# Five semaphore waits taken off GpSimd's block-diagonal keys in a decoder-layer kernel

## The chip, the core and the metric

The kernel runs on one core of a Trainium2 chip. The metric is the device time of one execution in microseconds (us). A time of before is the median of three runs of the same program; the trace comes from one more profiled execution.

## What is computed

One decoder layer on 16 sequences of 128 tokens with 256 features, in three parts with a layer norm behind each. Cut to what matters here:

```python
# 1: attention without softmax
x = _layernorm(x + (q * cumsum(k * v) * denom) @ Wo.T)
# 2: attention of 32 query heads of size 8 on a context with 8 key/value heads
scores = jnp.einsum('bkgsd,bktd->bkgst', qh, kh) / scale
weights = jax.nn.softmax(scores, axis=-1)
x = _layernorm(x + jnp.einsum('bkgst,bktd->bkgsd', weights, vh))
# 3: feed-forward net on values rounded in blocks of 32 to 8 bits
h = mx_layernorm(bf16_round(x), ln_w, ln_b)
h = mx_gelu(mx_linear(h, W1, b1))
x = _layernorm(x + bf16_round(bf16_round(x) + mx_linear(h, W2, b2)))
```

## The kernel before, in words

The 16 sequences are worked on as eight pairs, p = 0 to 7, two sequences b = 0, 1 each. Tokens lie on the 128 partitions. The order of the instructions is written out by hand for each of the five engines: a head, then a `step` that is run four times (t = 5 to 8), then a tail. In one step the stages of several pairs are interleaved: in step t, pair t-2 begins its part 2, pair t-3 ends it, pair t-4 does the first half of its feed-forward net and pair t-5 the second. So the step t = 5 deals with the keys of pair 3, and the step t = 8 with those of pair 6. Each engine runs its own list in order, and engines are tied by counting semaphores only.

Part 2 is what the change touches. All engines take part in it:

- GpSimd (POOL). `keys_rounded` (lines 543 and 546) splits the keys of a pair into a high and a low part, `k3r`. `keys(p, b, u)` (line 562) multiplies them with a mask, so that the four key heads of the half u lie on a block diagonal in `kbd`. Four such products belong to a pair, each 96 partitions x 512. `kbd` has one buffer for each b and u, so a product of pair p may be written only when TensorE has done with pair p-1: that is what the wait on `s_sbm` (scores less maximum) is for. `weight3` (line 600) and `shift3` (line 606) belong to the feed-forward net of pair p-2: weight and shift of its layer norm. In the step they stand before and after the first key product:

```python
weight3(p[4]); keys(p[2], 0, 0); shift3(p[4]); keys(p[2], 0, 1)
split_xt_high(p[0]); ffn_out(p[5]); residual3(p[5]); split_xt_low(p[0])
```

- TensorE (PE). `scores_a` (line 2149) makes scores only to find their maxima. `maxT` (line 2161) transposes the maxima, `scores_b` (line 2183) makes scores less the maximum, `weigh` (line 2196) the weighted values, `values_back` (line 2204) transposes these. `x1T` (line 2133) transposes the queries. `ffn_up`, `ffn_down`, `h_T` (line 2219) and `g_T` belong to the feed-forward net. In the step PE's order after the last scores of b = 0 is: `x1T`, `maxT(p[3], 1)`, `ffn_down(p[5], 0)`, `values_back`, `x1T`, `ffn_down(p[5], 1)`, `scores_a` x2, `scores_b` x2, `out_proj`, `scores_b` x2, `scores_a(p[2], 0, 2)`, `h_T(p[4])`.
- VectorE (DVE). `maxima` (line 1350) reduces scores. When the eight of one b are there, `max_high` (line 1357, a CAST to bf16) and `max_low` (line 1361, the rest) write them into `mx`; `max_low` counts `s_ml` up. `q_times_sum` (line 1321) follows, and then `quantise_h` (first line 1438), which needs the result of `shift3`. The last of its seven instructions (line 1451, `hq`) releases `h_T`.
- ScalarE (ACT) copies the transposed maxima (`maxT`, line 876), then the values (line 892), the queries (line 859), the feed-forward result (`y2_copy`, line 943), and takes the exponentials (line 888). `hT_copy` is line 898.

The wait on `s_ml` in `keys` asks for 2p, that is for `max_low` of both sequences of pair p-1. No data of `keys` depends on it: `kbd` is neither read nor written by `max_low`. The wait on `s_kbd` for 5 is met when the product before it, by the same engine, is done.

Of the kernel before, what the change touches and what calls it, by code (L numbers as in the profile page):

```python
# [45 lines left out]
def decoder_kernel(nc: bass.Bass, x, xt, ctx3, ctxv, wkv, wq, wo, ln_wb, w1, bias, w2, tri, ident, diag, out):  # L46
# [17 lines left out]
    with ExitStack() as ctx:  # L64
# [6 lines left out]
        def sem(name):  # L71
            return ctx.enter_context(nc.semaphore(name))
# [177 lines left out]
        s_kbd = sem("keys_on_diagonal")  # L250
# [6 lines left out]
        s_ml = sem("max_low")  # L257
# [49 lines left out]
        LAST = NP - 1  # L307
# [35 lines left out]
        def later(p):  # L343

            return p > 0
# [123 lines left out]
        def _(pool):  # L469
# [80 lines left out]
            def keys(p, b, u):  # L550

                if not later(p) and b == 0 and u == 0:
                    pool.wait_ge(s_w["diag"], 16)
                if u == 0:
                    pool.wait_ge(s_k3r, 2 * p + 2)
                if later(p) and u == 0:
                    pool.wait_ge(s_sbm, 16 * (p - 1) + 8 * (b + 1))
                if p == 1 and b == 0 and u == 1:
                    pool.wait_ge(s_kbd, 5)
                if 3 <= p < LAST and b == 0 and u == 0:  # L560
                    pool.wait_ge(s_ml, 2 * p)
                gp.tensor_tensor(  # L562
                    kbd[0:MR, b, u, :, :],
                    k3r[:, b, u, :].bitcast(F32).unsqueeze(1).to_broadcast([MR, KU, P]),
                    diag_sb[0:MR, :].unsqueeze(2).to_broadcast([MR, KU, P]), ALU.mult).then_inc(s_kbd, 1)
# [56 lines left out]
            def head():  # L622
                keys_rounded(0)
                keys(0, 0, 0)
                split_xt_high(1)
                split_xt_low(1)
                keys(0, 0, 1)
                var_eps(0, mv1, ve1, s_mv1, s_ve1, 0)
                rstd(0, ve1, rs1, s_ve1, s_rs1, 0)
                var_eps(0, mv1, ve1, s_mv1, s_ve1, 1)  # L630
                keys(0, 1, 0)
                keys(0, 1, 1)
                rstd(0, ve1, rs1, s_ve1, s_rs1, 1)
# [2155 lines left out]
```

## Time and profile before

| | us |
|---|---|
| median of 3 runs | 299.63 (299.15 to 299.79) |
| the profiled execution, its time | 299.79 |
| its span, first to last instruction | 298.0 |
| PE busy | 274.5 (92%) |
| DVE busy | 255.2 (86%) |
| ACT busy | 226.3 (76%) |
| POOL busy | 177.9 (60%) |

The span is what the trace shows; 1.8 us lie around it. A busy PE is not one at its peak, since matmuls are pipelined. An engine's busy time also holds the time in which an instruction has been begun and stands still, and that matters in this case: of two instructions of one form one is often two to three times as long as the other. The chain that ended last is made of PE (36%), DVE (32%), instruction issue (11%), ACT (8%), POOL (5%) and DMA (5%) in turn: no engine bounds the whole, and the waits between them have to be read one by one.

### The profile page before, as it was taken

What the parts mean: (1) busy time and instruction counts of PE and PEld (TensorE: products, weight loads), DVE (VectorE), ACT (ScalarE), POOL (GpSimd) and SP (SyncE); (2) the same over time, 40 slices, a digit from 0 to 9 for tenths busy, and PEclk for the clock granted to TensorE, in tenths of its full rate; (3) what the DMA queues carried; (4) which work ended last, traced back from release to release, by engine and by line L of the source; (5) the groups of instructions that cost most, each with busy time, mean ns of one, the idle gap of its engine ahead of it and who ended that gap; (6) DMA issues with size and microseconds to landing.
All of it is one profiled execution on the core that took longest, in us unless ns stands there. A gap on an engine that the chain in (4) does not pass through costs nothing.

```text
span 298.0 us, 5342 instructions
## 1 busy us (share of the span) xinstructions
PE 274.5 (92%) x1640; PEld 164.5 (55%) x1640; DVE 255.2 (86%) x678; ACT 226.3 (76%) x386; POOL 177.9 (60%) x253
## 2 busy tenths in 40 slices
PE   7989998999978999999989999999697999998797
PEld 3866864676354755655555645674344453643453
DVE  3389999996899799979998899979986999699963
ACT  4481876398977779977997799889977999977442
POOL 2826673576747777866786867676766451551142
PEclk9999999999999999999999999999959999999999
DMA  7940120020030001030013001200010000010002
GB/s 248 341 126 10 37 100 0 14 64 4 1 112 0 4 2 32 2 121 0 0 33 115 4 2 31 81 8 0 7 44 4 0 3 0 2 36 0 18 20 73
DMA packets 11053, 12.68 MB, mean 43 GB/s; under 512 B 3216, under 2 KB 8336, under 8 KB 10768
## 3 DMA queue, kind: packets, MB, share of 16 engines
q1 hardware_dynamic: 10592, 11.55, 12.2%
q10 hardware_dynamic: 432, 0.79, 0.8%
q8 instruction: 13, 0.21, 0.3%
q14 instruction: 16, 0.13, 0.2%
HBM read 9.84 MB, written 2.10 MB: 40 GB/s over the span
## 4 chain that ended last, share of the span: by engine, by line
PE 36%; DVE 32%; issue 11%; ACT 8%; POOL 5%; DMA 5%; SPq 1%; POOLq 0%; DVEq 0%; ACTq 0%
PE bank L2149 7%; PE bank L2183 6%; DVE nm L1350 4%; DMA x_all<-in_w 3%; DVE st L1305 3%; PE bank L2196 3%; DMA xt_sb<-in_xt 2%; PE bank L2237 2%; DVE gz L1494 2%; DVE gq L1451 2%; PE bank L2034 2%; PE bank L2070 2%; POOL h_sb L606 2%; PE bank L2109 2%; DVE gz L1447 2%
## 5 line engine op out<-in xcount | busy, mean ns | idle before, releaser
L1350 DVE TENSOR_REDUCE nm<-bank 128x4 f32<-128x512 f32 x128 | 83.9, 678 | 3.2 <-PE bank L2149 2.8
L888 ACT ACTIVATE p_sb<-bank 128x512 f32<-128x512 f32 x128 | 71.7, 598 | 15.6 <-PE bank L2183 14.6
L2149 PE MATMUL bank<-kbd,xT 96*128 96x512 f32 x128 | 57.6, 471 | 5.2 <-ACT xT L859 3.0
L2183 PE MATMUL bank<-xT,kbd 104*128 104x512 f32 x128 | 53.5, 452 | 1.1 <-ACT p_sb L888 0.9
L562 POOL TENSOR_TENSOR kbd<-k3r,diag_sb 96x512 fp32r<-96x512 f32 x32 | 33.8, 1064 | 20.8 <-PE bank L2183 17.0
L2149 PEld LDWEIGHTS bank<-kbd,xT 96*128 96x128 f32 x128 | 24.2, 193 | 27.7 <-DVE nm L1350 18.7
L2196 PE MATMUL bank<-p_sb,va_sb 128*32 128x512 f32 x256 | 33.8, 612 | 1.0 <-ACT p_sb L888 0.9
L507 POOL TENSOR_SCALAR ve<-mv 128x2 f32<-128x2 f32 (+1 forms) x36 | 9.4, 262 | 40.0 <-DVE mv L1311 38.9
L2183 PEld LDWEIGHTS bank<-xT,kbd 104*128 104x128 f32 x128 | 24.4, 194 | 11.6 <-ACT p_sb L888 7.4
L512 POOL TENSOR_TENSOR rs<-ve,nhalf 128x2 f32<-128x2 f32 (+1 forms) x36 | 25.6, 712 | 4.0
L2070 PE MATMUL bank<-wkv_r,xt_r 128*128 128x512 f32 x84 | 24.8, 411 | 1.2 <-DVE r_sb L1328 1.2
L859 ACT ACTIVATE xT<-bank 96x512 fp32r<-96x512 f32 x32 | 18.6, 589 | 6.0 <-PE bank L2133 5.8
L902 ACT ACTIVATE y_sb<-bank 128x512 bf16<-128x512 f32 x32 | 19.1, 596 | 5.1 <-PE bank L2237 4.7
L912 ACT ACTIVATE gT<-bank 128x1024 bf16<-128x1024 bf16 x16 | 16.3, 1019 | 5.0 <-PE bank L2249 5.0
L1305 DVE BATCH_NORM_STATS2 st<-r_sb 128x6 f32<-128x256 f32 x48 | 19.2, 414 | 0.4
L2237 PE MATMUL bank<-w1T,hT 128*128 128x512 bf16 x64 | 19.1, 379 | 0.0
L2034 PE MATMUL bank<-zero_b 128*128 128x512 bf16 x80 | 19.1, 379 | 0.0
L2133 PEld LDWEIGHTS bank<-idr,x 128*96 128x96 f32 x128 | 14.3, 164 | 7.6 <-issue 5.3
L612 POOL TENSOR_TENSOR s_sb<-y_sb,xb_all 128x512 bf16<-128x512 bf16 x7 | 8.3, 1184 | 16.9 <-ACT y_sb L943 16.9
L2070 PEld LDWEIGHTS bank<-wkv_r,xt_r 128*128 128x128 f32 x84 | 15.1, 189 | 4.5 <-issue 1.6
L2133 PE MATMUL bank<-idr,x 128*96 128x128 f32 x128 | 17.0, 258 | 0.5 <-ACT x L824 0.5
L908 ACT ACTIVATE g_sb<-y_sb 128x1024 bf16<-128x1024 bf16 x16 | 16.9, 1056 | 0.3
(135 smaller groups left out, 622.4 us busy)
## 6 DMA issues: line engine op xcount, KB each, us to landing
xt_sb<-in_xt SPq DMA_DIRECT2D x8, 256.0 KB, 3.1
x_sb<-in_x SPq DMA_DIRECT2D x8, 256.0 KB, 3.1
out_dram<-o_sb SPq DMA_DIRECT2D x7, 256.0 KB, 2.2
k_sb<-in_ctx SPq DMA_DIRECT2D x8, 192.0 KB, 2.8
w_raw<-in_w SPq DMA_DIRECT2D x1, 1024.0 KB, 6.9
x_all<-in_w SPq DMA_DIRECT2D x1, 1024.0 KB, 9.4
p_sb<-in_wkv ACTq DMA_DIRECT2D x2, 256.0 KB, 3.9
cv_sb<-in_ctxv SPq DMA_DIRECT2D x8, 64.0 KB, 2.3
```

The source lines that it names most:

```text
L512: gp.tensor_tensor(rs[:, part(b)], ve[:, part(b)], nhalf[:, part(b)], ALU.pow).then_inc(rs_ready, batches(b))
L562: gp.tensor_tensor(kbd[0:MR, b, u, :, :], k3r[:, b, u, :].bitcast(F32).unsqueeze(1).to_broadcast([MR, KU, P]), diag_sb[0:MR, :].unsqueeze( ...
L888: sc.activation(p_sb[:, k, :], bankB[k % 2][:, :], ACT.Exp, scale=SCORE_SCALE).then_inc(s_ex, 1)
L1305: ve.bn_stats(st[:, b, :], rows).then_inc(st_ready, 1)
L1350: ve.tensor_reduce(nm[:, b, u, g, :], bankA[(2 + k + 11 * b) % 2][:, :].rearrange("p (k t) -> p k t", k=KU), AX.X, ALU.max, negate=True).t ...
L2034: mm(bankB[0][:, :], zero_b[:, 0:P], zero_b[:, :], start=True, stop=True)
L2070: last = mm(bankP[b][:, :], xt_r[:, a, c, b, :], wkv_r[:, w, c, :], start=c == 0 and n == 0, stop=c == KC - 1 and n == len(PARTS) - 1)
L2133: last = mm(bk[0:MR, g * P:(g + 1) * P], x3[:, b, u, g, :, :].rearrange("p a r -> p (a r)"), idr[:, :], start=True, stop=True)
L2149: mm(bankA[(2 + k + 11 * b) % 2][:, :], xT[0:MR, b, u, g, :], kbd[0:MR, b, u, :, :].rearrange("r k t -> r (k t)"), start=True, stop=True). ...
L2183: mm(bankB[k % 2][:, :], kbd[0:MR + 2 * KU, b, u, kk, :], xT[0:MR + 2 * KU, b, u, :, :].rearrange("r g s -> r (g s)"), start=True, stop=Tr ...
L2196: last = mm(value_bank(p, b)[VW * k:VW * (k + 1), :], va_sb[:, at0:at0 + VW], p_sb[:, u * KU + k, :], start=u == 0, stop=u == U - 1, tile_ ...
L2237: last = mm(bk[:, :], hT[:, c, b, :], w1T[:, c, cols], start=False, stop=c == KC - 1)
```

## The change

Two conditions with their waits are taken out of `keys`, and nothing else:

```diff
                 if later(p) and u == 0:
                     pool.wait_ge(s_sbm, 16 * (p - 1) + 8 * (b + 1))
-                if p == 1 and b == 0 and u == 1:
-                    pool.wait_ge(s_kbd, 5)
-                if 3 <= p < LAST and b == 0 and u == 0:
-                    pool.wait_ge(s_ml, 2 * p)
                 gp.tensor_tensor(
```

Five instructions lose a wait: `keys(1, 0, 1)` the one on the product before it, and `keys(p, 0, 0)` for p = 3, 4, 5 and 6 the one on `max_low`. No instruction is added, removed or moved. On POOL, around the first key product of pair 3 in the first of the four steps, there stands before (each row: number, line, operation, out<-in, shape, the semaphores waited for; `h_sb` is written by `weight3` and `shift3`):

```order
87 L512 TENSOR_TENSOR rs<-ve,nhalf 128x2 [waits var_eps3]
88 L600 TENSOR_TENSOR h_sb<-h_sb,lnwb_sb 128x512 [waits h_normalised]
89 L562 TENSOR_TENSOR kbd<-k3r,diag_sb 96x512 [waits max_low,scores_less_max,ctx_rounded]
90 L606 TENSOR_TENSOR h_sb<-h_sb,lnwb_sb 128x512 [waits h_weighted]
91 L562 TENSOR_TENSOR kbd<-k3r,diag_sb 96x512
```

and of the changed kernel, whose lines from there on are four lower:

```order
87 L512 TENSOR_TENSOR rs<-ve,nhalf 128x2 [waits var_eps3]
88 L596 TENSOR_TENSOR h_sb<-h_sb,lnwb_sb 128x512 [waits h_normalised]
89 L558 TENSOR_TENSOR kbd<-k3r,diag_sb 96x512 [waits scores_less_max,ctx_rounded]
90 L602 TENSOR_TENSOR h_sb<-h_sb,lnwb_sb 128x512 [waits h_weighted]
91 L558 TENSOR_TENSOR kbd<-k3r,diag_sb 96x512
```

All rows stand where they stood; `max_low` is gone from row 89, and the same in the three steps that follow.

## Rows read from the trace of the kernel before

**Rows 1.** Stretches: length, busy PE, PE weight loads, DVE, ACT, POOL; granted PE clock, DMA.

```profile
131.37:162.82 31.45, 29.54 (x184) 18.28 (x180) 28.74 (x75) 26.95 (x48) 23.25 (x31) 1.00 0.13 38
215.00:222.00 7.00, 6.33 (x22) 3.50 (x25) 6.92 (x15) 6.18 (x13) 5.14 (x7) 0.54 0.16 47
```

**Rows 2.** Chain of waits, 96 to 166 us: start us, us, what.

```profile
162.35 0.31 DVE mx L1361
...
162.83 0.13 POOL kbd L562
```

**Rows 3.** Waits of the whole span: us in total, times, longest.

```profile
POOL kbd L562 <- DVE mx L1361: 3.4, 4, 0.9
```

**Rows 4.** Timeline of POOL in the second step: start us, us, engine, line, operation.

```profile
128.92 1.59 POOL L600 TENSOR_TENSOR h_sb<-h_sb,lnwb_sb 128x512 f32<-128x512 f32 x1 [0.92 <-DVE h_sb L1388]
131.36 1.04 POOL L562 TENSOR_TENSOR kbd<-k3r,diag_sb 96x512 fp32r<-96x512 f32 x1 [0.85 <-DVE mx L1361]
132.36 1.28 POOL L606 TENSOR_TENSOR h_sb<-h_sb,lnwb_sb 128x512 bf16<-128x512 f32 x1
...
135.75 1.19 POOL L612 TENSOR_TENSOR s_sb<-y_sb,xb_all 128x512 bf16<-128x512 bf16 x1 [0.53 <-ACT y_sb L943]
```

**Rows 5.** Timeline of DVE in the same stretch.

```profile
130.61 0.24 DVE L1357 CAST mx<-nm 128x32 bf16<-128x32 f32 x1
130.89 0.30 DVE L1361 TENSOR_TENSOR mx<-nm,mx 128x32 bf16<-128x32 f32 x1
131.99 0.69 DVE L1321 TENSOR_TENSOR vh_sb<-bank,q_sb 128x512 f32<-128x512 f32 x1 [0.79 <-ACT q_sb L868]
133.68 0.69 DVE L1438 TENSOR_REDUCE am<-h_sb 128x16 f32<-128x512 bf16 x1 [1.00 <-POOL h_sb L606]
...
135.96 1.13 DVE L1449 TENSOR_SCALAR z<-z 128x512 bf16<-128x512 int16 x1
```

**Rows 6.** Timeline of DVE and POOL at three meetings of the two.

```profile
53.49 1.04 POOL L562 TENSOR_TENSOR kbd<-k3r,diag_sb 96x512 fp32r<-96x512 f32 x1
54.28 0.35 DVE L1357 CAST mx<-nm 128x32 bf16<-128x32 f32 x1
...
80.70 1.26 POOL L546 TENSOR_TENSOR k3r<-k_sb,k3r 32x512 fp32r<-32x512 f32 x1
...
81.17 0.95 DVE L1361 TENSOR_TENSOR mx<-nm,mx 128x32 bf16<-128x32 f32 x1
...
105.61 1.15 POOL L619 TENSOR_TENSOR r_sb<-x_all,s_sb 128x512 f32<-128x512 f32 x1
106.15 0.89 DVE L1451 TENSOR_TENSOR hq<-z,sc 128x512 bf16<-128x512 bf16 x1
106.72 1.46 POOL L534 TENSOR_TENSOR xt_r<-xt_sb,xt_r 128x512 fp32r<-128x512 f32 x1
```

**Rows 7.** Timeline of PE and ACT in the second step.

```profile
131.89 0.22 PE L2161 MATMUL bank<-idb,mx 128*72 128x128 bf16 x1
...
137.75 0.51 PE L2149 MATMUL bank<-kbd,xT 96*128 96x512 f32 x1 [0.41 <-DVE nm L1350]
138.57 0.40 PE L2219 MATMUL bank<-idb,hq 128*128 128x128 bf16 x4 [0.31 <-DVE hq L1451]
...
139.06 0.60 ACT L898 ACTIVATE hT<-bank 128x512 bf16<-128x512 bf16 x1 [0.95 <-PE bank L2219]
```

**Rows 8.** Timeline of POOL and PE in the fourth step, the same instructions.

```profile
194.29 1.04 POOL L562 TENSOR_TENSOR kbd<-k3r,diag_sb 96x512 fp32r<-96x512 f32 x1 [0.86 <-DVE mx L1361]
...
200.10 0.40 PE L2149 MATMUL bank<-kbd,xT 96*128 96x512 f32 x1
200.44 0.40 PE L2219 MATMUL bank<-idb,hq 128*128 128x128 bf16 x4
```

**Rows 9.** Timeline of DVE and POOL in the head, `wz` are weights.

```profile
40.70 3.58 DVE L1292 TENSOR_TENSOR wz<-w_raw,win 128x512 int16<-128x512 f32 x3
40.74 2.99 POOL L562 TENSOR_TENSOR kbd<-k3r,diag_sb 96x512 fp32r<-96x512 f32 x2 [0.40 <-PE bank L2183]
```

## The prediction

> **What bounds the kernel now.** I read the busy times first. In a step of 31.45 us PE is busy for 29.54, DVE for 28.74 and ACT for 26.95 [rows 1]: nobody has much room, and none is full. So the chain of waits comes next. In the third step it runs from DVE's `max_low` (`mx`, line 1361) into POOL's first key product (`kbd`) [rows 2]; `shift3` (line 606) is next on POOL, and DVE waits for that. The sum of waits prices the link that the change cuts: POOL stands 3.4 us in four waits for `max_low`, 0.85 each [rows 3]. The timelines of one step show what surrounds it. POOL ends `weight3` at 130.51, waits, makes the key product from 131.36, then `shift3` to 133.64 [rows 4]; DVE's `quantise_h` starts at 133.68 after standing 1.00 us for it [rows 5]. PE's transpose of the maxima, `maxT`, comes at 131.89 [rows 7]. The steps repeat to a few hundredths of a us at a distance of 31.46, so I work through the second (p = 4) and carry it over, except where the fourth differs.
>
> At first sight the four waits cost 0.85 us each on a chain that counts, and the change gives back up to 3.4 us. The point to check is what the earlier product collides with.
>
> **The condition that is left.** The other wait of `keys(4, 0, 0)`, for the last `scores_b` of the pair before, does not replace the removed one: the idle time before the product is put down to `max_low`, in rows 4 and 8, and a wait for two semaphores is put down to the one that came last. How long before it the scores were there the rows do not say; PE's list puts them ahead of `weigh`, `x1T` and `maxT`, which starts at 131.89 [rows 7]. The product will start at about 130.47, as `weight3` ends.
>
> **Who waits for whom at the SBUF.** DVE's `max_high` (the CAST) starts at 130.61 and `max_low` at 130.89 [rows 5]. With the wait both ran while POOL was idle. Without it POOL's product runs from 130.47 to 131.51, 0.14 us ahead of the CAST. What happens then is seen elsewhere. A CAST of this form that starts at 54.28, while a key product runs until 54.53, takes 0.35 us instead of 0.24 and ends 0.10 after the product. A `max_low` that starts at 81.17, while POOL's line 546 runs until 81.96, takes 0.95 us instead of 0.30 and ends 0.16 after it [rows 6]. So either instruction stands until the POOL instruction is done. When two POOL instructions follow each other without a pause, DVE gets its turn between them: `hq` waits for line 619 (to 106.76), ends at 107.04, and the POOL instruction issued at 106.72 is the one that stands, 1.46 us long [rows 6]. The other way round POOL gets its turn between two of DVE: in the head three `wz` products took 3.58 us beside two key products of 2.99 us in all, each in turn [rows 9].
>
> By the Trainium skill (SBUF — State Buffer, section Who interferes with whom) VectorE and GpSimd share one port pair as an exclusive lock for a whole instruction, and a cast or an operation with two SBUF inputs needs it. The three meetings of rows 6 agree: a loser stands to the end and is not just slowed. Were both only slowed, as by a shared bandwidth, `max_low` would be late by tenths and the time would stay at 299.6.
>
> **Parts of the sum, second step.** (1) The product runs 130.47 to 131.51. (2) The CAST is let in behind it and ends at 131.51 + 0.10 = 131.61. (3) `shift3` has been issued at 131.47 and takes its turn at once when the CAST is done, since `max_low` is issued only 0.04 us after the CAST's end (130.85 to 130.89 in rows 5). It ends about 1.27 after its issue, at 132.74, where it ended at 133.64. (4) `max_low` stands behind `shift3` and ends at 132.74 + 0.16 = 132.90 instead of 131.19: **1.71 us later**. (5) `q_times_sum`, next on DVE, starts at 132.94 instead of 131.99 and ends at 133.63. (6) So `quantise_h` starts at 133.66 instead of 133.68. The gain of `shift3`, 0.90 us, is gone: the DVE wait for POOL has become a wait behind `max_low`.
>
> Queued behind `max_low` is also PE. `maxT` at 131.89 [rows 7] has its weights loaded just before, at about 131.83; now 0.07 behind the new end of `max_low`, at 132.97: 1.14 us later. (The other 0.57 is room: PE was busy with `x1T` then.) Behind it in PE's list stand `ffn_down`, `values_back` (through ACT, which copies the maxima first) and `x1T`, then the scores. The timeline shows no idle mark on PE from `maxT` to the second pair of `scores_b`, so I let the 1.14 us pass through to there, and through ACT's `y2_copy` and exponentials too. Then it meets room. `scores_a(4, 0, 2)` at 137.75 had stood 0.41 us for DVE, and `h_T` at 138.57 another 0.31 us for `hq` [rows 7]. How much room that is, the fourth step tells, where both follow without a pause: `scores_a` 5.81 us and `h_T` 6.15 us after the key product [rows 8], against 6.39 and 7.21 here (from 131.36 [rows 4]). The room is 0.58 at the one and 1.06 at the other, and DVE, which took it, will be early: POOL's `ffn_out` (line 612, at 135.75 [rows 4]) comes 1.14 us later too, so that DVE's line 1449, 1.13 us long at 135.96 because it stood behind it [rows 5], is done before it. `h_T` is then 1.14 - 1.06 = **0.08 us** late. `hT_copy` on ACT started at 139.06 after 0.95 idle [rows 7]: ACT was free at 138.11, now at 139.25, so the copy is up to 0.19 late, and a part of that is caught up behind it. I take 0.05 us for each of the first three steps, with 0 and 0.4 as bounds (0.4 if `hq` stands behind two of POOL's instructions as it does now): 0.15 us.
>
> **Fourth step** (p = 6). Here, as just seen, there is no room at all [rows 8]; POOL has one instruction less in this step (there is no pair left for `split_xt_high`), and `hq` does not hold `h_T` up. The 1.14 us stays, less 0.1 or so that PE regains further on where it waits for DVE. Behind it comes DVE's `residual1`, which waits for PE; after that DVE is full (6.92 of 7.00 us at 215 to 222 [rows 1]) and hands the delay on to the tail. I take 1.0 us, bounds 0 (the tail has cover that I do not see) and 1.2.
>
> **Head** (`keys(1, 0, 1)`). The removed wait left 0.08 us between two products. DVE's second `wz` was let in there, and it would be let in without the pause, as `hq` was [rows 6]. Then nothing changes: 0. If the pause was what let it in, the second `wz` ends one product later and the third is free earlier: +0.15 [rows 9]. I take 0.
>
> **Sum.** 0.15 + 1.0 + 0 = 1.15 us on the profiled execution's 299.79, 300.94. This execution was 0.16 above the median of 299.63, so the forecast is **300.8**.
>
> **Rivals.** *The early product pays (faster).* If `max_low`, not `shift3`, gets in when the CAST is done, it ends at about 131.61 + 0.30 = 131.91 and PE's `maxT` is only 0.14 late. `shift3` ends near 132.9, `quantise_h` is 0.7 early, DVE's line 1449 slips in ahead of `ffn_out`, and `hq` comes over 1 us earlier. PE then gains its two idle times, 0.41 + 0.31 = 0.72 [rows 7], less 0.14: 0.6 us a step, 1.8 in three, nothing in the fourth: 299.63 - 1.8 = 297.8. It decides at the 0.04 us between CAST and `max_low`. Against it: in the head each engine's waiting instruction got in as soon as the other's was done [rows 9], and `shift3` would have been waiting since 131.47, `max_low` not yet. The same result would come if the CAST did not need the port. The skill (VectorE: DVE Perf Modes, section Mode 2×_2P) ties the use of both ports to one source and an output in SBUF with even outer dimensions, and rows 6 show this CAST standing. Chance 0.16.
>
> *Room absorbs it all.* The fourth step's delay is taken up in the tail, where POOL and DVE wait for each other, or `maxT` is less late than I think: within 299.3 to 300.2. Chance 0.18.
>
> *More is lost.* `shift3` follows the key product without letting the CAST in; then `max_low` stands behind three POOL instructions, another 1.2 us, of which no step can take up anything: 3 x 1.2 + 2.3 = 5.9, 305.5. Or the three steps pay 0.4 each: 302.0. Or the gap on PE brings the granted clock down in one more stretch: it was 0.54 at 215 to 222 [rows 1], which is near the lower level, and such a stretch of 7 us on a full PE could cost 3 us. Chance together 0.14, most of it near 302.
>
> **How the numbers follow.** The main case has 0.52. A difference under 0.2% (0.6 us) is about what the measurement cannot tell from no change. Of the main case 0.44 is over 300.23 and 0.08 below. Slower: 0.44 + 0.14 = 0.58. Same: 0.08 + 0.18 + 0.01 = 0.27. Faster: 0.15. The range from 299.0 to 302.8 leaves out most of the faster rival and the far end of the slower one, some 0.2.
>
> **What would show it.** In the trace of the changed kernel: the first key product of pairs 3 to 6 starts as line 596 ends, with no idle time before it; the CAST takes some 1.0 us and `max_low` some 1.2; `maxT` on PE has an idle mark of about 1.1 us that names `mx`; the distance of the steps stays at 31.5; and from the fourth step on all is 1 us late. If `max_low` takes 0.3 us or so and the steps shrink to 30.9, the faster rival is true. I would be wrong altogether if DVE and POOL settle the port by another rule than first come, or if the tail has room.

## The result, and the profile after

The changed kernel takes **309.22 us** (median; 307.99 to 310.21) against 299.71 us of the kernel before on the same chip: 1.0298 times as long, 95% interval 1.0222 to 1.0375. The forecast was 300.8 us with a range of 299.0 to 302.8, so the sign was right and the size wrong by a factor of eight. The profiled execution took 309.94 us, with a span of 308.2.

The steps first, from one first key product (`kbd`) to the next; columns as in [rows 1].

```profile
99.24:132.91 33.67, 30.54 (x180) 19.49 (x180) 30.63 (x76) 26.88 (x48) 22.99 (x32) 0.95 0.08 22
132.91:167.16 34.25, 30.52 (x180) 19.51 (x180) 31.24 (x76) 26.86 (x48) 23.02 (x33) 0.95 0.14 46
167.16:200.97 33.81, 30.68 (x180) 19.66 (x180) 30.63 (x76) 26.86 (x48) 23.00 (x32) 0.95 0.10 27
```

Each step is 2.2 to 2.8 us longer than the 31.46 of before, and TensorE's granted clock is 0.95 where it was 1.00 [rows 1]. DVE's busy time rose from 28.7 to 30.6 with the same work: some of its instructions stand longer. POOL's timeline in the first of these steps answers to [rows 4]:

```profile
97.69 1.59 POOL L596 TENSOR_TENSOR h_sb<-h_sb,lnwb_sb 128x512 f32<-128x512 f32 x1 [0.92 <-DVE h_sb L1384]
99.24 1.03 POOL L558 TENSOR_TENSOR kbd<-k3r,diag_sb 96x512 fp32r<-96x512 f32 x1
100.23 1.26 POOL L602 TENSOR_TENSOR h_sb<-h_sb,lnwb_sb 128x512 bf16<-128x512 f32 x1
101.46 1.03 POOL L558 TENSOR_TENSOR kbd<-k3r,diag_sb 96x512 fp32r<-96x512 f32 x1
102.46 0.61 POOL L529 TENSOR_SCALAR xt_r<-xt_sb 128x512 fp32r<-128x512 f32 x1
```

and DVE's to [rows 5]:

```profile
99.38 2.21 DVE L1353 CAST mx<-nm 128x32 bf16<-128x32 f32 x1
101.62 1.02 DVE L1357 TENSOR_TENSOR mx<-nm,mx 128x32 bf16<-128x32 f32 x1
102.49 0.68 DVE L1317 TENSOR_TENSOR vh_sb<-bank,q_sb 128x512 f32<-128x512 f32 x1
```

The change does what it says: the product starts as `weight3` (line 596) ends. But `max_high`, the CAST, stands 2.21 us where it took 0.24. It is let in neither during the product nor between the product and `shift3` (line 602); it ends 0.13 us after `shift3` has handed over at 101.46. `max_low` then stands behind the second product and ends at 102.64, 3.40 us after the first product's start. In the second step the CAST stands even through the second product:

```profile
133.05 3.21 DVE L1353 CAST mx<-nm 128x32 bf16<-128x32 f32 x1
```

PE waits 1.89 us for it; over the whole span its four waits of this kind come to 8.2 us:

```profile
102.70 0.32 PE L2157 MATMUL bank<-idb,mx 128*72 128x128 bf16 x1 [1.89 <-DVE mx L1357]
```

```profile
PE bank L2157 <- DVE mx L1357: 8.2, 4, 2.5
```

The chain of waits from 99 to 108 us shows what comes next (start, us, what; `x8` is a group of eight):

```profile
99.38 2.22 DVE mx L1353
...
101.62 1.03 DVE mx L1357
...
102.70 0.32 PE bank L2157
103.02 0.21 PE bank L2256
103.23 1.71 PE bank L2258 x8
...
106.33 0.88 PE bank L2258 x8
```

Eight matmuls of line 2258 (`ffn_down`) take 1.71 us behind the wait and 0.88 us three us later. The granted clock is 0.50, its lower level of 1.2 GHz, from 102.46 to 105.87, and so for 3.4 us in each of the four steps. Before, it was low only at 215.5 to 222.3, 6.8 us; the changed kernel has that stretch too, at 225.36 to 235.56, 10.2 us. So two things were lost in each step: time behind a late `max_low`, and TensorE's clock. The experiments price each, and ask why the CAST was not let in.

### The profile page after: what moved, and what is told of

Its sections match the earlier page's. It is cut to its first block, busy times and chain, and to the rows that moved or that the text cites. A ratio compares the mean times of both kernels' runs of the same rounds, so it can differ in the third digit from the quotient of the medians.

```text
span 308.2 us, 5342 instructions
## 1 busy us (share of the span) xinstructions
PE 280.2 (91%) x1640; PEld 169.8 (55%) x1640; DVE 264.1 (86%) x678; ACT 226.6 (74%) x386; POOL 177.6 (58%) x253
## 4 chain that ended last, share of the span: by engine, by line
PE 42%; DVE 35%; issue 10%; ACT 6%; POOL 3%; DMA 2%; ACTq 0%; DVEq 0%; POOLq 0%
PE bank L2179 6%; PE bank L2145 6%; DVE nm L1346 5%; PE bank L2258 4%; DVE mx L1353 3%; DVE st L1301 3%; PE bank L2105 3%; PE bank L2066 3%; DVE gq L1447 2%; PE bank L2079 2%; PE bank L2192 2%; DVE gz L1490 2%; DVE gz L1443 2%; DMA p_sb<-in_wq 2%; PE bank L2233 2%
## 5 line engine op out<-in xcount | busy, mean ns | idle before, releaser
L2145 PE MATMUL bank<-kbd,xT 96*128 96x512 f32 x128 | 56.6, 463 | 4.2 <-ACT xT L855 3.0
L2192 PE MATMUL bank<-p_sb,va_sb 128*32 128x512 f32 x256 | 34.7, 627 | 1.0 <-ACT p_sb L884 0.9
L2258 PE MATMUL bank<-w2T,gT 128*128 128x256 bf16 x128 | 20.0, 309 | 0.0
L2129 PEld LDWEIGHTS bank<-idr,x 128*96 128x96 f32 x128 | 15.4, 175 | 6.9 <-issue 4.7
L2129 PE MATMUL bank<-idr,x 128*96 128x128 f32 x128 | 18.1, 268 | 0.0
```

Source lines behind the costliest of these rows:

```text
L2129: last = mm(bk[0:MR, g * P:(g + 1) * P], x3[:, b, u, g, :, :].rearrange("p a r -> p (a r)"), idr[:, :], start=True, stop=True)
L2145: mm(bankA[(2 + k + 11 * b) % 2][:, :], xT[0:MR, b, u, g, :], kbd[0:MR, b, u, :, :].rearrange("r k t -> r (k t)"), start=True, stop=True). ...
L2192: last = mm(value_bank(p, b)[VW * k:VW * (k + 1), :], va_sb[:, at0:at0 + VW], p_sb[:, u * KU + k, :], start=u == 0, stop=u == U - 1, tile_ ...
L2258: last = mm(dst, gT[:, b, c, :], w2T[:, c, :], start=False, stop=c == FC - 1)
```

## The experiments

**Which of the waits.** The kernel before without the head's wait alone (`a1_no_kbd`), and without the four waits for `max_low` alone (`a2_no_ml`):

```diff
a1_no_kbd
-                if p == 1 and b == 0 and u == 1:
-                    pool.wait_ge(s_kbd, 5)
a2_no_ml
-                if 3 <= p < LAST and b == 0 and u == 0:
-                    pool.wait_ge(s_ml, 2 * p)
```

> The kernel before with only the wait of keys(1, 0, 1) on the product before it taken out. Theory M (the waits on max_low are all of it): no change, 299.6 +- 0.4, and the two products of 2.99 us in all stay as they are, since the trace of the changed kernel shows the three wz products at 3.58 us there too. Rival K (this wait is a part of it): over 301.

> The kernel before with only the four waits on max_low taken out. Theory M: all of the loss, 308 to 310, a step of 33.7 to 34.3 us instead of 31.46. Rival K: 305 or less.

`a1_no_kbd`: 300.5 us, ratio 1.0027 [0.9995, 1.0060]. `a2_no_ml`: 309.36 us, 1.0325 [1.0261, 1.0389]. The four waits are the whole of it: `a1_no_kbd` lies 0.5 us over the band that I had given it, but its interval holds "no change". Where the head's wait goes, the `wz` products there take 3.58 us and the two key products 2.99 us in all, as in [rows 9].

**The fourth step alone.** The wait stays for p = 3 to 5:

```diff
-                if 3 <= p < LAST and b == 0 and u == 0:
+                if 3 <= p < LAST - 1 and b == 0 and u == 0:
```

> The kernel before with only the wait of keys(6, 0, 0) on max_low taken out. By theory M with equal prices a quarter of the loss: 302.0. If the fourth step has less room than the others, as the prediction had it, more: 302.5 to 303. If the steps pay only together, under 300.5.

303.65 us, 1.0140 [1.0095, 1.0185]: 2.8 to 5.5 us, against 9.7 for all four in `a2_no_ml`. The traces, one execution each, put it lower. From the fourth `weight3` to the last instruction the kernel before takes 106.15 us, `a4_last_step` 108.61 and the changed kernel 108.77: 2.5 and 2.6 us more. Of the 3.4 us between the spans of `a4_last_step` and the kernel before, 0.87 lie ahead of the first step, where the two kernels are the same. So, up to the end of the program, the fourth step costs about what each of the others does (2.2 to 2.8).

**The clock.** The changed kernel with eight matmuls of a tile of zeros ahead of `maxT`, so that PE has work while it waits:

```diff
+            def warm_f(p, n):
+                pe.wait_ge(s_gTc, 2 * p + 2)
+                for _ in range(n):
+                    mm(bankF[:, :], zero_b[:, 0:P], zero_b[:, :], start=True, stop=True)
...
+                if on[5]:
+                    warm_f(p[5], 8)
                 if on[3]:
                     maxT(p[3], 1)
```

> The changed kernel with eight zero matmuls (0.21 us each, bank F, free at that time) ahead of maxT in each of the four steps, so that PE does not idle for the 1.9 us that it waits for mx. Tells the price of the low clock (3.4 us at 1.2 GHz in each step) from that of the late max_low. Theory C (half of the loss is the clock): the granted clock stays at 1.00 in the steps, and they take about 32.5 us, 304.5 in all. Rival (the late max_low alone sets the step): the clock stays up and the step stays near 33.8, 308 or more.

304.26 us, 1.0160 [1.0104, 1.0216]. The granted clock stays at 1.00 in its steps, and the CAST stands as long as in the changed kernel (2.23 us). The windows of the first two steps:

```profile
98.48:130.87 32.39, 30.86 (x188) 19.05 (x188) 30.79 (x76) 26.88 (x48) 23.16 (x33) 1.00 0.09 23
130.87:163.83 32.96, 30.91 (x188) 19.09 (x188) 31.37 (x76) 26.85 (x48) 23.12 (x32) 1.00 0.15 47
```

1.3 us shorter than the changed kernel's steps each; about half of the loss is the clock. A second witness needs no other kernel. In `e2_ask_mid` (below) PE waits 1.89 us for `maxT` in the first step and 1.90 in the third, and the clock fell behind the second wait but not behind the first:

```profile
97.89:130.16 32.27, 29.07 (x179) 18.38 (x180) 30.68 (x77) 26.87 (x48) 23.01 (x33) 1.00 0.08 25
...
164.55:198.39 33.84, 30.62 (x179) 19.63 (x180) 30.68 (x77) 26.90 (x48) 23.02 (x33) 0.95 0.09 27
```

Same waits, same DVE time; PE's matmuls take 1.55 us more at the lower level, and the step is 1.57 longer.

**A pause between the product and `shift3`.** The changed kernel, with `shift3` waiting until the product ahead of it has been written:

```diff
             def shift3(p):

                 pool.wait_ge(s_h1, upto(p, None))
+                if 0 < p < 5:
+                    pool.wait_ge(s_kbd, 4 * (p + 2) + 1)
```

> The changed kernel, but in the four steps shift3 waits until the key product ahead of it is done (a pause of about 0.1 us between the two on POOL). Theory P (the CAST got no turn because POOL went over from the product to shift3 without a pause): the CAST ends 0.1 us behind the product, 1.15 us long and not 2.21, max_low then stands behind shift3 only, and the time is that of the prediction's main case, 300.8 to 302. Rival (POOL keeps the port whatever the pause): 308 or more, the CAST at 2.2 us.

**294.87 us, 0.9859 [0.9807, 0.9911]**: faster than both kernels. POOL and DVE in its first step:

```profile
97.70 1.04 POOL L558 TENSOR_TENSOR kbd<-k3r,diag_sb 96x512 fp32r<-96x512 f32 x1
98.90 1.32 POOL L604 TENSOR_TENSOR h_sb<-h_sb,lnwb_sb 128x512 bf16<-128x512 f32 x1 [0.17 <-POOL kbd L558]
100.19 1.03 POOL L558 TENSOR_TENSOR kbd<-k3r,diag_sb 96x512 fp32r<-96x512 f32 x1
```

```profile
97.84 1.00 DVE L1355 CAST mx<-nm 128x32 bf16<-128x32 f32 x1
98.87 0.30 DVE L1359 TENSOR_TENSOR mx<-nm,mx 128x32 bf16<-128x32 f32 x1
99.21 0.69 DVE L1319 TENSOR_TENSOR vh_sb<-bank,q_sb 128x512 f32<-128x512 f32 x1
100.25 0.69 DVE L1436 TENSOR_REDUCE am<-h_sb 128x16 f32<-128x512 bf16 x1 [0.36 <-POOL h_sb L604]
```

A pause of 0.17 us lets in both: the CAST ends 0.10 behind the product, just as my step (2) had it, and `max_low` 0.33 later, ahead of `shift3` and not behind it as I had expected (with 300.8 to 302 us). `shift3` still comes early, and PE's `maxT` waits for nobody. The steps are 30.42, 30.42 and 30.32 us.

**Other ways to the same pause.** The kernel before with the wait for `max_low` moved from the product to `shift3` (`b5_ml_shift`), and, with the wait so moved, `shift3` issued ahead of both products (`b4_swap`):

```diff
b4_swap and b5_ml_shift
-                if 3 <= p < LAST and b == 0 and u == 0:
-                    pool.wait_ge(s_ml, 2 * p)
...
                 pool.wait_ge(s_h1, upto(p, None))
+                if 0 < p < 5:
+                    pool.wait_ge(s_ml, 2 * (p + 2))
b4_swap alone
-                if on[2]:
-                    keys(p[2], 0, 0)
                 if on[4]:
                     shift3(p[4])
                 if on[2]:
+                    keys(p[2], 0, 0)
                     keys(p[2], 0, 1)
```

> The changed kernel's early product with the wait on max_low moved on to shift3; the wait in the head is left out too only in so far as it is in the kernel before, it stays. POOL's product runs from weight3's end, the CAST stands behind it alone, and max_low follows before shift3. Theory: CAST 1.1 us, max_low 0.7 us later than before, maxT 0.2 us later, shift3 0.3 us earlier: 298.5 to 300.5. Rival (the CAST stands on for lack of a turn even though POOL waits): a deadlock is excluded, since POOL is idle then; 303 or more if PE's order loses more than that.

> The kernel before with shift3 ahead of keys(p, 0, 0) in the step, and the wait on max_low moved to shift3; the wait on the product in the head stays. POOL then meets CAST and max_low in no case, and shift3 ends 1.0 us earlier. Theory: quantise_h starts 0.9 us earlier, line 1449 gets ahead of ffn_out, and a step shortens by 0.5 to 0.9: 296.5 to 298. Rival (PE sets the step, and has no more than its two idle times of 0.72 to give, or the second product comes too late for scores_a): 299 to 300.5.

296.59 us, 0.9888 [0.9847, 0.9929], and 295.83 us, 0.9879 [0.9826, 0.9932], both below what I had expected; steps near 30.3. In `b4_swap` POOL still waits 0.85 us for `max_low`, and the step is 1.1 us shorter all the same: `shift3` ends 3.72 us after `weight3` has started (98.20 to 101.92), and 4.72 in [rows 4]. But the gain does not grow with that: in `b5_ml_shift` `shift3` ends 4.46 us after `weight3`'s start, only 0.26 earlier than before, and its steps are 30.31 us. What the steps of `b1_pause`, `b4_swap` and `b5_ml_shift` share is that line 1449 of `quantise_h`, which stood 1.13 us behind POOL's `ffn_out` [rows 5], now gets ahead of it. In the second step of `b5_ml_shift`:

```profile
134.72 0.29 DVE L1449 TENSOR_SCALAR z<-z 128x512 bf16<-128x512 int16 x1
134.90 1.15 POOL L612 TENSOR_TENSOR s_sb<-y_sb,xb_all 128x512 bf16<-128x512 bf16 x1 [0.91 <-ACT y_sb L943]
```

So, once `max_low` is in time, it is likely that `shift3` need only come early enough for this; no run tests it by itself.

**Is it the CAST?** The changed kernel with `max_high` as a maximum of `nm` with itself:

```diff
-                ve.tensor_copy(max_part(p, b, 0), nm[:, b, :, :, :]).then_inc(s_mh, 1)
+                ve.tensor_tensor(max_part(p, b, 0), nm[:, b, :, :, :], nm[:, b, :, :, :], ALU.max).then_inc(s_mh, 1)
```

> The changed kernel, but max_high is a tensor_tensor (the maximum of nm with itself) and not a CAST of one input; same values, same output. Theory F (a form that needs only a read of the shared kind gets its turn between two of POOL's instructions, as hq does, and the CAST doesn't): it ends some 0.2 us behind the first product, at 1.2 us length, and the time falls to 301 to 303. Rival P (only the missing pause counts): it stands through shift3 too, over 2 us, and the time stays at 308 or more.

310.59 us, 1.0369 [1.0315, 1.0423]; it stands 2.27 us in all four steps. Not the CAST's form.

**Does it ask too early, or is any gap enough?** Three kernels put a memset of a scratch tile on DVE ahead of `max_high`, so that it asks later within the product; one puts a memset of a single column on POOL between product and `shift3`. The declarations of the scratch tiles are left out here and below.

```diff
c1_late_cast (256 columns), e2_ask_mid (448), e1_ask_late (640)
             def max_high(p, b):
+                if b == 1 and 1 < p < 6:
+                    ve.memset(pad_sb[:, :], 0.0)
c4_small
                 pool.wait_ge(s_h1, upto(p, None))
+                if 0 < p < 5:
+                    gp.memset(pad_sb[:, 0:1], 0.0)
```

> The changed kernel with a memset of 128x256 on DVE (0.27 us, it touches nothing else) ahead of the max_high of each of the four steps, so that max_high asks some 0.45 us after the first product has started instead of 0.14 us, still with 0.55 us of the product to go. If DVE loses its turn because it asked too early in the product (the order of the requests), max_high now gets it between the product and shift3: its record shows about 0.7 us, max_low follows in time, and the time falls towards 295 to 298 us. If it loses its turn because shift3 is already standing ready behind the product, nothing changes there: max_high shows 1.9 us (2.2 less 0.27), and the time stays at 308 to 311. This second I hold for likelier.

> The same with 128x448 (0.43 us): max_high asks about 0.46 us after the product's start, between the 0.30 that lost and the 0.54 that won elsewhere. By the theory of early asking it shows 0.8 us or 1.8 us and so narrows the bound; where the pair decides it shows 1.8 us and 307 to 311 us as in the other.

> The changed kernel with a DVE memset of 128x640 ahead of max_high in the four steps: from 128x256 (0.27 us) and 128x1536 (1.34 us) it takes 0.59 us, so max_high asks some 0.62 us after the first product's start, 0.4 us before its end. The cases in which DVE did get its turn between two two-input GpSimd instructions asked 0.54 to 0.57 us after the first had started (hq, wz); those that lost it asked 0.14 and 0.30 us after. If how early DVE asks decides, max_high now shows about 0.7 us and shift3 starts or runs some 0.2 us longer, max_low stands behind shift3 or in it, and the time is 297 to 302 us. If the pair product and shift3 decides, max_high shows 1.6 us and the time is 307 to 311. I give the first six in ten.

> The changed kernel with a GpSimd memset of one column (128x1) between the first product and shift3 in the same four steps, with no wait of its own. If a gap, or an instruction of another kind, between the two GpSimd instructions is all that DVE needs, max_high shows 1.0 us as with the pause on the product's end, and the time is 295 to 297 us. If only an idle GpSimd lets it in (the pause on a semaphore), max_high stands 2.2 to 2.4 us and the time stays at 308 to 311.

307.84 us (1.0275 [1.0246, 1.0305]), 308.17 (1.0269 [1.0206, 1.0332]), 308.33 (1.0273 [1.0236, 1.0309]) and 309.19 (1.0316 [1.0274, 1.0359]). I held the late request for the likelier cause in `e1_ask_late`, and it fell:

```profile
97.52 1.04 POOL L559 TENSOR_TENSOR kbd<-k3r,diag_sb 96x512 fp32r<-96x512 f32 x1
98.52 1.27 POOL L603 TENSOR_TENSOR h_sb<-h_sb,lnwb_sb 128x512 bf16<-128x512 f32 x1
```

```profile
97.71 0.59 DVE L1352 MEMSET pad_sb<- 128x640 f32 x1
98.22 1.66 DVE L1356 CAST mx<-nm 128x32 bf16<-128x32 f32 x1
```

Whether it asks 0.14, 0.30, 0.50 or 0.70 us after the product's start, the CAST of the first step ends 2.35 or 2.36 us after it. And POOL's small memset does not let it in; what did, in `b1_pause` and `b5_ml_shift`, was a stretch in which POOL waited.

**Size, or the pair of instructions.** A cast of 128x512 in `max_high`'s place, at once (`f2_big_cast`) and behind a memset (`f3_big_late`); and the changed kernel with `shift3` ahead of both products and no wait for `max_low` anywhere (`f1_swap_free`).

```diff
f2_big_cast (without the memset), f3_big_late
             def max_high(p, b):
+                if b == 1 and 1 < p < 6:
+                    ve.memset(pad_sb[:, :], 0.0)
+                    dve.wait_ge(s_w["ln"], 16)
+                    ve.tensor_copy(pad_b[:, :], lnwb_sb[:, :, :].rearrange("p a d -> p (a d)"))
f1_swap_free
-                if on[2]:
-                    keys(p[2], 0, 0)
                 if on[4]:
                     shift3(p[4])
                 if on[2]:
+                    keys(p[2], 0, 0)
                     keys(p[2], 0, 1)
```

> The changed kernel with a cast of 128x512 (f32 to bf16, a constant into a scratch tile) ahead of max_high in the four steps, so that a large instruction asks 0.14 us after the product's start in max_high's place; max_high has 128x32. The instructions that did get their turn elsewhere (hq, wz) had 512 columns. If the size or the time it needs decides, the cast ends about 1.3 us after the product's start and shift3 stands for it, 1.5 us long. If not, the cast stands through shift3 as max_high did, 2.4 us.

> The same with a memset of 128x512 (0.48 us) ahead of the large cast, so that it asks some 0.5 us after the product's start, as hq and wz did. If size and a late request must come together, the cast gets in here (ends 1.3 us after the product's start) and not in the kernel ahead of this one. If the pair of GpSimd instructions decides, it stands through shift3 in both.

> The changed kernel with shift3 issued ahead of both key products of the step, and no wait for max_low at all: weight3, shift3, product, product follow each other without a pause, and max_high asks 0.14 us after shift3 has started. If it is the pair product and shift3 at whose boundary DVE gets no turn, max_high is let in between shift3 and the first product (about 1.3 us), max_low stands behind that product, and the time is 296 to 300 us. If no back-to-back boundary lets this instruction in, it stands 2.2 us or more here too, and the time is 305 to 311. I give the second six in ten.

`f2_big_cast` (310.25 us, one run) missed its own plan: the cast began 0.02 us after the product's start, as `weight3` ended, and ran at once, POOL's product stood for it (1.37 us long), and `max_high` behind it stood 2.33 us through product and `shift3`. In `f3_big_late` (313.93 us, one run) the large cast asked 0.56 us after the product's start:

```profile
100.20 1.03 POOL L560 TENSOR_TENSOR kbd<-k3r,diag_sb 96x512 fp32r<-96x512 f32 x1
101.20 1.26 POOL L604 TENSOR_TENSOR h_sb<-h_sb,lnwb_sb 128x512 bf16<-128x512 f32 x1
102.43 1.22 POOL L560 TENSOR_TENSOR kbd<-k3r,diag_sb 96x512 fp32r<-96x512 f32 x1
```

```profile
100.76 1.99 DVE L1355 CAST pad_b<-lnwb_sb 128x512 bf16<-128x512 f32 x1
```

It too stood through `shift3`, and was let in between `shift3` and the second product, which stood for it (1.22 instead of 1.03). `f1_swap_free` shows the pair the other way round:

```profile
98.23 1.29 POOL L602 TENSOR_TENSOR h_sb<-h_sb,lnwb_sb 128x512 bf16<-128x512 f32 x1
99.48 2.04 POOL L558 TENSOR_TENSOR kbd<-k3r,diag_sb 96x512 fp32r<-96x512 f32 x2
```

```profile
98.19 0.24 DVE L1352 CAST mx<-nm 128x32 bf16<-128x32 f32 x1
98.46 1.21 DVE L1356 TENSOR_TENSOR mx<-nm,mx 128x32 bf16<-128x32 f32 x1
```

Here `shift3` waits 0.14 us for `weight3`'s result, which it reads, and the CAST slips in there; my expectation had missed that pause. `max_low` stands behind `shift3` only and is let in ahead of the product. 296.02 us, 0.9882 [0.9844, 0.9919], with none of the removed waits. So the boundary matters: from product to `shift3` neither `max_high` nor a stand-in for it got in, in any of the 39 steps, in twelve kernels, that had the two back to back; from `shift3` to product it did, but for the second step of seven kernels. From product to product DVE gets in too. In the head of the changed kernel, where the wait between the two is gone, the second is issued at 42.46 as the first ends (40.95 + 1.55), and it takes 1.48 us instead of 1.03 because a `wz` product is let in ahead of it:

```profile
40.91 3.58 DVE L1288 TENSOR_TENSOR wz<-w_raw,win 128x512 int16<-128x512 f32 x3
40.95 2.99 POOL L558 TENSOR_TENSOR kbd<-k3r,diag_sb 96x512 fp32r<-96x512 f32 x2 [0.39 <-PE bank L2179]
```

**What a late `max_low` costs.** The version with the pause, with a memset between `max_high` and `max_low`:

```diff
d1_late_low (768 columns), d2_later_low and e3_low_four (1536)
             def max_low(p, b):
+                if b == 1 and 1 < p < 6:
+                    ve.memset(pad_sb[:, :], 0.0)
```

> The version with the pause, and a memset of 128x768 on DVE (about 0.8 us) between max_high and max_low of the four steps: max_high gets in as before, max_low asks inside shift3 and stands behind it, which is the course that my prediction had told. Prediction's arithmetic: the first three steps absorb it, the fourth pays about 1 us, so 295.5 to 297. The theory by now (the rest of the step follows DVE's delay one for one, and TensorE's granted clock falls where its wait for mx nears 2 us): each step loses about 1 us with the clock up, so 298 to 300; near 306 if max_low stands behind the second product too.

> The same with a memset of 128x1536 (about 1.6 us), so that max_low asks inside the second product and ends about 3.8 us after the first product has started, against 3.4 in the changed kernel and 1.5 with the pause alone. If the lateness of max_low is the whole cause, wherever it comes from, this kernel is as slow as the changed one or slower: 308 to 312 us, with the granted clock at 1.2 GHz for 3.4 us in each step. If the changed kernel's loss came from shift3 or the products starting at another time, it stays under 304.

> The pause in all four steps, and the memset of 128x1536 (1.34 us) between max_high and max_low, which in the kernel before this one met a fourth step without the pause. TensorE should wait 1.3 us for mx in each of the four steps at the full clock, each step 1.3 us longer than with the pause alone: 294.9 + 4 x 1.3 = 300.1, so 299.5 to 301.5. Over 304 would say that the fourth step pays more than one for one even so.

In `d1_late_low` and `d2_later_low` the fourth step had no pause, unlike what their expectations say; their totals, 300.26 us (1.0017 [0.9994, 1.0040]) and 304.30 us (1.0166 [1.0135, 1.0196]), hold a fourth step of the changed kernel's kind, and I read them by their first three. In `d2_later_low` `max_low` was not kept out by the second product either and ended 2.85 us after the first product's start, not at 3.8, so that its expectation was not put to the test as meant; nor was that of `d1_late_low`, where `max_low` did not stand behind `shift3` (last section). So no run here took the course that the prediction describes, with `max_low` 2.43 us after the product's start. `e3_low_four` has the pause in all four: 301.61 us, just over the 299.5 to 301.5 expected; by the ratio, 1.0037 [1.0005, 1.0070] against 0.9859 of `b1_pause`, it lost 5.3 us, 1.33 a step. First steps of `b1_pause`, `d1_late_low` and `e3_low_four`, each a kernel of its own:

```profile
97.70:128.12 30.42, 29.02 (x179) 18.35 (x180) 29.10 (x76) 26.87 (x48) 23.19 (x32) 1.00 0.08 23
```

```profile
99.40:130.31 30.91, 29.11 (x180) 18.38 (x180) 29.43 (x77) 26.87 (x48) 23.12 (x32) 1.00 0.11 34
```

```profile
99.82:131.53 31.71, 29.09 (x179) 18.40 (x180) 29.91 (x77) 26.87 (x48) 23.13 (x32) 1.00 0.07 21
```

Put in a table, with the changed kernel's first two steps (us; `max_low`'s end is counted from the first product's start):

| first step of | `max_low` ends | PE waits for `mx` | clock | step |
|---|---|---|---|---|
| `b1_pause` | 1.47 | 0 | 1.00 | 30.42 |
| `d1_late_low` | 2.06 | 0.55 | 1.00 | 30.91 |
| `e3_low_four` | 2.86 | 1.35 | 1.00 | 31.71 |
| `a3_warm` | 3.43 | 0.15 behind the zeros | 1.00 | 32.39 |
| `e2_ask_mid` | 3.41 | 1.89 | 1.00 | 32.27 |
| changed kernel | 3.40 | 1.89 | 0.95 | 33.67 |
| changed kernel, second step | 3.99 | 2.48 | 0.95 | 34.25 |

At the full clock a step grows by 1.97 us while `max_low` comes 1.96 later (first row to fourth), and the rows between follow to 0.1: one for one, or nearly. The clock adds 1.3 to 1.6. It did not fall behind the waits of 1.35 us in any of `e3_low_four`'s four steps.

## Why the prediction was wrong, step by step

- **Step (1)**, the product starts as `weight3` ends: right.
- **Step (2)**, "The CAST is let in behind it and ends at 131.51 + 0.10": **this is the step that failed**, and (3) with it, since `shift3` did not take its turn when the CAST was done but at once behind the product. In the changed kernel the CAST ends at 101.59, 1.32 us behind the product's end of 100.27. The prediction rested on "first come", and that did not hold here: the CAST had begun at 99.38, `shift3` was issued at 100.23 and went first. I had read two meetings with POOL idle afterwards, and one (`hq` between lines 619 and 534) where DVE was let in back to back [rows 6], and made a rule of them. By the Trainium skill (SBUF — State Buffer, section Who interferes with whom) the shared port pair is an exclusive lock; the trace agrees that a loser stands whole instructions, 2.21 and 3.21 us here. That section of the Trainium skill also gives the pair to whoever issues first; there the measurement differs, as just told, and it decides.
- **Step (4)**: the predicted end of `max_low` was 132.90 - 130.47 = 2.43 us after the product's start. It was 3.40, and 3.99 in the second step.
- **Steps (5) and (6)**: `q_times_sum` and `quantise_h` inherit that and begin 3.25 and 3.85 us after the product's start (102.49 and 103.09), 0.78 and 0.66 later than forecast; `maxT` is 0.96 later. The wait for `shift3` is gone, as I had it, and a wait behind `max_low` stands in its place.
- **The room in the first three steps**: I took 0.05 us each, 31.51. With `max_low` at 2.43, the table's line gives 30.42 + (2.43 - 1.47) = 31.38. That is an estimate, since no run took this course; by it the term was right to 0.13 us for the course that it assumed. What happened came 0.97 us later, at one for one.
- **The fourth step**: by [rows 8] I gave it 1.0 us, 1.14 less the 0.1 that it would regain. From the removed wait's place (0.85 earlier) to the next pair's product the kernel before takes 26.68 + 0.85 = 27.53 us, `b1_pause` 27.51, `a3_warm` 29.48 and the changed kernel 31.04. To there it loses 3.5 us, more than the other steps, as I had it: 1.9 for the late `max_low` and 1.6 for the clock. But up to the last instruction only 2.6 are left: the tail gives back 0.9 where I had allowed 0.1. Whether 1.0 was right for a `max_low` at 2.43 no run shows.
- **The head**: 0 forecast, nothing measurable found.
- **The clock**: I had given it one more stretch, as a small part of the rival "more is lost". It fell in every step of the changed kernel, 3.4 us each, and the later stretch grew by 3.4 us.

The first step of the changed kernel, taken apart by two runs: 30.42 in `b1_pause`; 1.97 more in `a3_warm`, for the late `max_low`; and 1.28 more in the changed kernel, for the clock, 33.67.

**The rivals.** "More is lost" named this mechanism ("`shift3` follows the key product without letting the CAST in") and priced it at 305.5 us; `a3_warm`, which has it without the fall of the clock, took 304.3. But I put most of its 0.14 on the mild end. "The early product pays" had the gain right: once `max_low` gets in, the steps are 1.04 us shorter than before, where I had 0.6, and line 1449 slips in ahead of `ffn_out` as it said. Its gate, which I set at the 0.04 us between CAST and `max_low`, was in these runs whether the CAST gets in ahead of `shift3` at all.

**What stays open.** Why the boundary from product to `shift3` keeps DVE out while that from `shift3` to product lets it in. It is not the form of DVE's instruction, nor when it asks, nor a short POOL instruction between; the large cast was kept out too. Two products back to back let DVE in, so `shift3` as the follower may be what matters, but nothing here tells why it would. Nor is settled why DVE is kept out at the second boundary as well in the second step of seven kernels, the changed one among them, and not of `a2_no_ml` and `b3_tt`.

## What to carry over

A wait that looks like a plain loss on one engine can be the only gap in which another gets at a shared port. Before removing it, look which instructions of the other engine run in that gap, and whether the waiting engine will then issue back to back; if so, keep a pause, but place it where it costs least: here 0.17 us between product and `shift3` in place of 0.85 ahead of the product, or `shift3` moved first, turned a loss of 9.5 us into a gain of 3.5 to 4.2 (by the ratios of `f1_swap_free`, `b4_swap` and `b1_pause`). And where a late operand makes TensorE wait, price the clock apart from the wait.

## What the runs showed of the hardware that I had not expected

- DVE instructions of 128x32, 0.24 us long, stood 2.2 and 3.2 us behind two and three GpSimd instructions back to back. A pause of 0.17 us, or of 0.14 in `f1_swap_free`, ended it; a GpSimd memset of 0.09 us between them did not.
- At or behind waits of 1.9 us and more TensorE's clock fell to 1.2 GHz for 3.4 us in most steps (6.8 in one of `f3_big_late`), but not in all: with waits of 1.9 us it stayed up in one step of `e2_ask_mid`, of `a2_no_ml` and of `d1_late_low`, and with one of 2.6 us in `d2_later_low`. Each fall of 3.4 us cost 1.3 to 1.6 us.
- `max_low` does not always stand behind GpSimd. In `d1_late_low` it followed a DVE memset and ran in 0.23 us in the midst of `shift3`, which ran on at its 1.32 us. In the second product of `d2_later_low` and `e3_low_four` it ran in the same way, 0.22 to 0.24 us; in the fourth step of `d1_late_low`, again behind the memset, it took 0.36 and ended 0.15 us after the second product. I have no explanation; the record stands here:

```profile
99.53 1.00 DVE L1356 CAST mx<-nm 128x32 bf16<-128x32 f32 x1
100.61 0.70 DVE L1360 MEMSET pad_sb<- 128x768 f32 x1
101.23 0.23 DVE L1362 TENSOR_TENSOR mx<-nm,mx 128x32 bf16<-128x32 f32 x1
```

```profile
100.60 1.32 POOL L605 TENSOR_TENSOR h_sb<-h_sb,lnwb_sb 128x512 bf16<-128x512 f32 x1 [0.17 <-POOL kbd L559]
```
